# Which engine issues the high edge-row copies of fills 4 to 7

**Profile.** One profiled execution on the slowest core, in us unless ns is written; L12 is line 12 of the kernel. 1 busy time (PEld: TensorE's weight loads), 2 busy tenths in 40 slices (PEclk: granted clock), 3 DMA queues, 4 the chain that ended last, 5 costly groups with the idle time before them and its releaser, 6 DMA issues.

```text
span 4555.3 us, 119878 instructions
## 1 busy us (share of the span) xinstructions
PE 3886.2 (85%) x42978; PEld 3716.9 (82%) x42978; DVE 3443.2 (76%) x4865; ACT 1879.6 (41%) x4652; POOL 2539.8 (56%) x919
## 2 busy tenths in 40 slices
PE   0000489999999999999999999999999999999986
PEld 0000389999999999999999999999999999999985
DVE  8999677777777777777777777777777777777773
ACT  0000144544444454444444444444444444444432
POOL 1000386666666666666666666666666666666640
PEclk9999999999999999999999999999999999999998
DMA  9999336766666666666776666666766667666766
GB/s 398 428 428 428 139 90 143 167 159 162 152 162 157 159 154 162 161 160 152 165 165 157 161 154 166 158 158 151 165 158 158 153 164 165 157 162 152 163 144 155
DMA packets 667137, 830.25 MB, mean 182 GB/s; under 512 B 75600, under 2 KB 641584, under 8 KB 641872
## 3 DMA queue, kind: packets, MB, share of 16 engines
q1 hardware_dynamic: 666224, 820.69, 68.4%
q10 hardware_dynamic: 224, 0.70, 0.0%
HBM read 430.40 MB, written 202.03 MB: 139 GB/s over the span
## 4 chain that ended last, share of the span: by engine, by line
PE 72%; SPq 8%; DMA 3%; issue 3%; DVE 1%; ACT 1%; DVEq 0%; ACTq 0%
PE p L780 40%; PE p L822 24%; PE pt L790 6%; SPq L483 4%; DMA halo_top<-tile_lo 2%; DMA xt<-in_x_dram 2%; SPq L498 1%; PE pw L770 1%; SPq L475 1%; SPq L495 1%; ACT xt L535 0%; ACT tile_hi L558 0%; DVE tile_lo L711 0%; SPq L469 0%; DVE x1row L641 0%
## 5 line engine op out<-in xcount | busy, mean ns | idle before, releaser
L611 POOL TENSOR_TENSOR band<-mask,wrow 128x1548 f32<-128x1548 f32 x768 | 2461.1, 3206 | 1349.3 <-PE p L780 1330.0
L780 PE MATMUL p<-xt,band 128*128 128x127 f32 (+1 forms) x18432 | 2248.9, 279 | 15.4 <-ACT xt L535 8.3
L780 PEld LDWEIGHTS p<-xt,band 128*128 128x128 f32 x18432 | 2120.3, 192 | 23.1 <-ACT xt L535 11.9
L711 DVE TENSOR_TENSOR tile_lo<-pt,tile_hi 128x512 f16<-128x512 f32 x768 | 510.1, 687 | 804.1 <-ACT tile_hi L558 737.7
L822 PE MATMUL p<-taps_hi,tile_hi 128*128 128x192 f16 (+2 forms) x4224 | 1023.9, 247 | 84.8 <-DMA halo_top<-tile_lo 74.0
L535 ACT ACTIVATE xt<-xt,negmean 128x128 f32<-128x128 f32 x3072 | 937.2, 391 | 360.4 <-DMA xt<-in_x_dram 360.4
L558 ACT ACTIVATE tile_hi<-pt 128x512 f16<-128x512 f32 x768 | 444.4, 591 | 1431.3 <-PE pt L790 1430.9
L822 PE MATMUL p<-taps_lo,tile_hi 128*128 128x192 f16 (+2 forms) x4224 | 1020.4, 246 | 0.0
L822 PE MATMUL p<-taps_hi,tile_lo 128*128 128x192 f16 (+2 forms) x4224 | 982.4, 245 | 0.0
L650 DVE STREAM_TRANSPOSE strip<-x1row 128x1024 f32<-128x1024 f32 x384 | 877.2, 2284 | 0.0
L822 PE MATMUL p<-taps_bottom,halo_bottom 96*128 96x48 f16 (+2 forms) x4224 | 741.6, 186 | 0.0
(11 more groups left out here) (109 smaller groups left out, 1253.1 us busy)
## 6 DMA issues: line engine op xcount, KB each, us to landing
piece<-in_x_dram SPq DMA_DIRECT2D x96, 2048.0 KB, 22.1
xt<-in_x_dram SPq DMA_DIRECT2D x384, 512.0 KB, 5.2
out_dram<-strip SPq DMA_DIRECT2D x384, 512.0 KB, 7.3
halo_bottom<-tile_hi SPq DMA_DIRECT2D x768, 80.0 KB, 2.2
halo_top<-tile_hi SPq DMA_DIRECT2D x768, 80.0 KB, 2.1
halo_bottom<-tile_lo SPq DMA_DIRECT2D x384, 80.0 KB, 2.1
halo_top<-tile_lo SPq DMA_DIRECT2D x384, 80.0 KB, 2.1
taps_hi<-padded_taps SPq DMA_DIRECT2D x96, 124.0 KB
```

The source lines that it names most:

```text
L611: nc.gpsimd.tensor_tensor(band0[q % 2][:].rearrange("p n (a j) -> p n a j", j=K0), t["mask0"][:].rearrange("p (a j) -> p a j", j=K0).unsqu ...
L711: dve.tensor_tensor(tile_lo[:, tiles_of(f), 0:H], pt[f % 2][:], tile_hi[:, tiles_of(f), 0:H], ALU.subtract).then_inc(lo_done, 1)
L780: ins = nc.tensor.matmul(p0[q % 2][:, b, a:e], band0[q % 2][:, b * K0 + dx, 0:H], image[:, a + dx - 1:e + dx - 1], start=k == 0, stop=k == 2)
```

**Timings so far.**

| | before |
|---|---|
| median of 3 runs | 4552.64 us (4550.88 to 4554.36) |
| profiled execution, own time | 4557.05 us |
| its span | 4555.3 us |
| granted TensorE clock, mean | 0.992 |
| PE busy | 3886.2 us, 85% |
| DVE busy | 3443.2 us, 76% |
| ACT busy | 1879.6 us, 41% |
| POOL busy | 2539.8 us, 56% |
| SyncE's DMA queue q1 | 820.69 MB, 68.4% of 16 engines |

**Reference program.**

```python
# layer 0: 3x3 depthwise, weights made per image from the pooled, normalised input
x = x + _L0_conv_ref(_gn(x), w1, gamma, beta, running_mean, running_var, w2, b2, bias)
# layer 1: 9x9 depthwise, weights computed from a 2x2 metric per channel
x = x + _L1_conv_ref(_gn(x), diff_metric)
```

**Change tried.** ScalarE issues the four tile_hi copies of pair 2 after the high halves of fills 4 and 5 (and the normalising of fills 6 and 7), and those of pair 3 after the high halves of fills 6 and 7. SyncE goes on issuing the two tile_lo copies of these pairs, and all six copies of pairs 0 and 1. The number and the size of the copies are unchanged, and so is what TensorE waits for.

```diff
@@ SyncE, halo_copies(v, w) @@
             need(sp, lo_done, FILLS * v.u + HALVES * (w + 1))
             for edge in EDGE_PIXELS:
                 for part, tile in enumerate((tile_hi, tile_hi, tile_lo)):
+                    if w >= PAIRS // 2 and tile is tile_hi:
+                        continue
                     dst, src = halo_copy(edge, part, tile, w)
                     sp.dma_start(dst, src).then_inc(halo_in[w], 16)
@@ ScalarE @@
+        def halo_high(v, w):
+            need(act, hi_done, FILLS * v.u + HALVES * (w + 1))
+            for edge in EDGE_PIXELS:
+                for part in range(PARTS - 1):
+                    dst, src = halo_copy(edge, part, tile_hi, w)
+                    act.dma_start(dst, src).then_inc(halo_in[w], 16)
@@ ScalarE, step @@
             if a.real:
                 pair(a, 4, a)
+                halo_high(a, 2)
             if w.real:
                 centre(w, 2)
             if a.real:
                 for k in (6, 7):
                     high(a, k)
+                halo_high(a, 3)
```

**Effect.** Change in run time: -0.17%.

The changed kernel takes 4544.55 us (median of 20 runs, 4541.05 to 4555.22) against 4554.38 us for the kernel before in the same comparison: a ratio of 0.9983, 95% interval 0.9977 to 0.9990. It is about 10 us faster; 13 us slower was forecast.

What follows compares the result with a forecast made beforehand. TensorE was taken to set the time, so only its gaps counted: 32 + 29 us opened, 30 + 18 us closed, 13 us slower in sum, giving 4565 us; expected range 4510 to 4640 us.

Steps and rivals of the forecast that it cites:

- What closes in the steady steps: TensorE's edge-row waits in steady steps: low copies alone land about 2.5 us earlier, removing 30 of the remaining 33 us.
- What opens in the steady steps: Four ScalarE issues, 2.5 us, between fills 5 and 6 delay later work: 32 us in ordinary and 29 us in statistics steps.
- its margin: Ordinary step: 1.7 us between the end of VectorE's eviction (2529.1) and the start of conv0's third quad (2530.8).
- evictions at 0.5 us in each of 64 steps: Ordinary steps: VectorE's low halves come about 2.2 us later against a 1.7 us margin, losing 32 us in all.
- normalised fills at 0.9 us in 32 steps: Steps with a group's statistics: no margin before TensorE turns the fills; up to 1.5 us lost, 0.9 counted, 29 us in all.
- What closes at the end: Last steps, where SyncE issues without a break: half of a step's copies move, so 18 of 41 us edge-row wait close.
- The sign: Whole kernel: slightly slower, by 13 us, weakly held; chances 0.35 faster, 0.23 the same, 0.42 slower.
- the way to 4505 us: Strongest way to the other side: ScalarE's issues hold it up much less than 0.64 us each, nothing opens, 48 us won.
- the wide upper end: Range up to 4640 us: if each issue lasts twice as long on ScalarE, over 2.5 us more is lost per step.

**Why the prediction was wrong.**

**The cause.** Over the steady steps (up to the last conv0 matmul) ScalarE's issues cost TensorE about what SyncE's shorter list gives back: 45.5 us of waits opened and 42.8 us closed. The gain is left over at the end, where conv0 is over and no eviction of it can come late. The last conv0 matmul starts at 4404.9 us in both kernels; from there to the end it is 150.4 us before and 140.7 us after. That 9.7 us is the measured gain (4554.38 to 4544.55 us).

**What closes in the steady steps: counted as 30 us, 43 us were found.** It was right that the low copies, with no high copies ahead of them, come early enough for bank 2 of conv1. From 677 to 4380 us TensorE waited 37.0 us for edge rows before and 1.3 us after. The prediction left out a second wait that went with it, 7.1 us for VectorE's evictions of conv1. With the high copies left out of both engines, the steady waits fell by nearly as much, 42.6 us.

**What opens in the steady steps: counted as 61 us, 45.5 us were found.** The mechanism was as forecast: four issues hold ScalarE for 2.2 us, VectorE's low halves come late, an eviction of conv0 misses its margin, and in statistics steps the normalised fill comes late, there by way of VectorE's `columns`, for which ScalarE waits. With only pair 2's copies moved, the two waits were 46.9 us; with all issues moved behind fills 6 and 7 they were those of before, evictions 0.2 us over the span and normalised fills 0.5 us in the steady steps. The two terms were mis-sized: evictions at 0.5 us in each of 64 steps, 32 us, measured 24.4 us in 45 waits of 0.2 to 1.3 us; normalised fills at 0.9 us in 32 steps, 29 us, measured 21.1 us in 30 waits, 0.70 us each. One ordinary step was read, and its loss was given to all.

**What closes at the end: counted as 18 us, 9.7 us were found.** The wait for edge rows fell from 37.1 to 20.6 us behind conv0 (from 41.2 to 20.6 us counted from 4000 us on), close to the count. But TensorE's waits for low halves (1.0 to 4.1 us) and for conv1's evictions (1.3 to 3.6 us) grew there. The prediction counted a wait that ends and not what stands behind it. Leaving the copies out of both engines shortened the end by 16.9 us.

**The step that failed** is the sizing of the two steady terms in the sum 32 + 29 - 30 - 18 = 13 us. What opens was sized 15 us too high (61 against 45.5) and what closes 13 us too low (30 against 42.8). That is 28 of the 31 us between a loss of 31 us in the steady steps, as forecast, and none, as measured; it outweighs the 8 us that the end was counted too high. The sign followed.

**A wrong count beside it.** The prediction said that 8 of the 12 edge copies of a step move, and half of a step's copies at the end. A step has 24 edge copies, six for each of its four pairs; 12 is the number for pairs 2 and 3. So a third moves in every step. Only the 18 us of the end leaned on this.

**The named ways out.** Not to have ScalarE held up at all was the way to 4505 us; with the copies left out altogether the kernel took 4489.9 us. That run moves fewer bytes too, so it bounds the way rather than measures it. Issues that last twice as long on ScalarE, the reason for the wide upper end, were not the rule: the median issue took 0.62 us. In one step two of them took 2.41 us, and ScalarE was idle for 3.31 us before its next work.

**What was not foreseen: the two moves need each other.** Moving pair 2 alone gave 4559.68 us, no change that can be told (ratio 1.0008, 0.9999 to 1.0017). Moving pair 3 alone gave 4583.05 us, 27 us slower: SyncE's last copies of pair 2 then landed in 2.60 us instead of 2.12 us at the median, and the steady edge-row wait rose from 37.0 to 64.4 us. When pair 3 was held back until pair 2 had landed, that wait was 29.3 us and the landings took 2.12 us again. This supports that copies from the second queue delayed them. That SyncE's store alone did so is not borne out: in the steps compared the store began 1.55 us after pair 2's last issue when pair 3 was held back, and 1.56 us after it when it was not. It is not a clean proof, since the kernel with pair 3 held back took 5119.5 us, with pair 3's copies late for another reason. That pair 3's move keeps its 10 us at the end once pair 2 is on ScalarE as well, because SyncE then has only two copies of pair 2 left to bring home, is argued; no run tests it alone.

**What to carry to other kernels.**

When copies are moved to another engine's list, put a price on what that engine does next, over several steps and not one, and cut the span into stages before you sum: here the steady stage came out even and only the end paid. A difference of two sums of equal size has no sign to rely on; say so with the chances, or find the stage in which only one of the two applies. Before a small urgent copy leaves the queue that also carries large stores, look at what will be in flight beside it: issued by SyncE ahead of its own store, the edge copies landed in 2.1 to 2.2 us at the median; issued by ScalarE as the store began, those of halo_top took 9.8 us.

**What the runs showed of the hardware.**

- An issue of an 80 KB copy costs ScalarE what it costs SyncE: two in 1.26 us, against 1.23 to 1.40 us. It can begin while an activation still runs: the first one started at 2522.65 us, the activation of 2522.51 us lasted 0.81 us, and four issues left 2.19 us of idle time instead of the 2.5 us counted.
- A small copy in ScalarE's queue is not sheltered from large transfers in SyncE's. With pair 3 alone on ScalarE and its copies issued just before the 2 MB store, those of halo_top landed in 2.5 us at the median; held back until pair 2 had landed and so issued beside the store, in 9.8 us. With both pairs on ScalarE and pair 2's issues moved behind fills 6 and 7, two issues beside the store took 4.94 us in one step. In an ordinary step pair 3's issues began 3.4 us after fill 7 in the first of these placements and 2.0 us after it in the second, instead of at once; the kernels took 5119.5 and 4985.4 us against 4552.36 us, the latter with pair 2's copies late too. The Trainium skill, page "DMA: Bandwidth & Descriptors", section "Issuing engines are not separate DMA queues", says that DMAs started by different engines run on the same 16 DMA engines and interleave, and that starting them on several engines saves only the sequencer's time to initiate them. The landings of 9.8 us agree with the first, and the even balance of the steady steps, where what SyncE saved ScalarE spent, with the second.
